# A decoder layer: x for the linear layer loaded in 32x32 blocks and turned by VectorE, with the first normalisation folded into centred weights and a factor per row

**Profile.** The page is one execution under the profiler, slowest core; times in us unless marked ns, Lnnn a source line. Parts: engine busy times, 40 slices in busy tenths (PEclk is TensorE's granted clock), DMA queues, the critical chain, the costliest instruction groups (busy, mean ns, idle before and its releaser), DMA issues.

```text
span 595.2 us, 9035 instructions
## 1 busy us (share of the span) xinstructions
PE 568.0 (95%) x2978; PEld 463.2 (78%) x2978; DVE 432.8 (73%) x765; ACT 260.2 (44%) x545; POOL 254.2 (43%) x206
## 2 busy tenths in 40 slices
PE   5989999999969999999999999999999999999993
PEld 5977889897756787878778787877878787787782
DVE  5687775827788577776867877677777768777954
ACT  4352343443566254534625444372644446262412
POOL 0163424215448328607633851753385175344113
PEclk9999999999988999999999999999999999999998
DMA  8850303061303030230202013021101302100003
GB/s 302 276 157 18 125 11 131 0 160 37 127 15 106 2 107 35 70 106 0 106 7 98 35 70 106 0 106 32 73 35 70 106 0 106 35 0 0 1 2 141
DMA packets 28810, 43.38 MB, mean 73 GB/s; under 512 B 5684, under 2 KB 14132, under 8 KB 28792
## 3 DMA queue, kind: packets, MB, share of 16 engines
q1 hardware_dynamic: 28792, 43.15, 21.7%
HBM read 33.18 MB, written 6.29 MB: 66 GB/s over the span
## 4 chain that ended last, share of the span: by engine, by line
PE 84%; DVE 7%; POOL 4%; issue 3%; ACT 1%; DMA 0%; POOLq 0%; ACTq 0%; SPq 0%; DVEq 0%
PE bank L446 24%; PE bank L447 23%; PE bank L448 23%; PE bank L633 5%; PE bank L648 4%; PE bank L452 2%; PE bank L714 1%; POOL wide_lo L1488 1%; DVE raw L1049 1%; POOL rope_tmp L1548 1%; POOL xacc L1590 1%; DVE mid_lo L1014 1%; PE bank L482 1%; POOL k_rot L1518 1%; DVE xacc L1014 1%
## 5 line engine op out<-in xcount | busy, mean ns | idle before, releaser
L769 ACT ACTIVATE rope_tmp<-bank 64x512 f32<-64x512 f32 x160 | 94.7, 592 | 124.4 <-PE bank L448 93.1
L1548 POOL TENSOR_TENSOR rope_tmp<-rope_tmp,sinT 128x512 f32<-128x512 f32 x64 | 82.3, 1297 | 112.1 <-ACT rope_tmp L769 112.1
L446 PE MATMUL bank<-wide_hi,mid_hi 128*128 128x512 f32 x320 | 125.1, 391 | 2.0 <-DVE rope_tmp L1014 1.7
L447 PE MATMUL bank<-wide_lo,mid_hi 128*128 128x512 f32 x320 | 124.5, 389 | 0.0
L448 PE MATMUL bank<-wide_hi,mid_lo 128*128 128x512 f32 x320 | 124.5, 389 | 0.0
L446 PE MATMUL bank<-xnT_hi,wide_hi 128*128 128x512 f32 x256 | 101.7, 397 | 0.3 <-POOL wide_lo L1488 0.3
L1488 POOL TENSOR_TENSOR wide_lo<-raw,wide_hi 128x512 fp32r<-128x512 f32 x64 | 88.2, 1410 | 29.8 <-ACT wide_hi L769 29.8
L448 PE MATMUL bank<-xnT_hi,wide_lo 128*128 128x512 f32 x256 | 99.8, 390 | 0.0
L447 PE MATMUL bank<-xnT_lo,wide_hi 128*128 128x512 f32 x256 | 99.8, 390 | 0.0
L1014 DVE TENSOR_TENSOR rope_tmp<-bank,cosT 128x512 f32<-128x512 f32 x80 | 55.1, 688 | 49.9 <-ACT rope_tmp L769 49.1
L769 ACT ACTIVATE mid_hi<-bank 128x512 fp32r<-128x512 f32 x65 | 33.6, 602 | 105.5 <-PE bank L648 105.5
(11 more groups left out here) (128 smaller groups left out, 831.0 us busy)
## 6 DMA issues: line engine op xcount, KB each, us to landing
raw<-in_L_xattn_Wq SPq DMA_DIRECT2D x8, 1024.0 KB, 7.2
raw<-in_L_xattn_Wo SPq DMA_DIRECT2D x8, 1024.0 KB, 5.2
v_scratch<-turned SPq DMA_DIRECT2D x16, 256.0 KB, 2.2
v_now<-v_scratch SPq DMA_DIRECT2D x8, 512.0 KB, 3.3
k_rot<-k_rot SPq DMA_DIRECT2D x7, 512.0 KB, 3.0
raw<-in_ctx SPq DMA_DIRECT2D x8, 256.0 KB, 4.1
q_mem<-in_L_xattn_Wv SPq DMA_DIRECT2D x4, 512.0 KB, 4.9
q_mem<-in_L_xattn_Wk SPq DMA_DIRECT2D x4, 512.0 KB, 5.9
```

Of the source, the lines that this page charges most:

```text
L446: pe.matmul(dst, lhs[0], rhs[0], start=first, stop=False)
L447: pe.matmul(dst, lhs[0], rhs[1], start=False, stop=False)
L769: return act.activation(dst, src, ACT.Copy)
L1548: pool.tensor_tensor(swapped[:, b, :], swapped[:, b, :], sinT[:, t * UTOK:(t + 1) * UTOK], ALU.mult).then_inc(rope_sin, 1)
```

**Starting point.**

| | us |
|---|---|
| median of 3 runs | 597.12 (595.93 to 597.38) |
| the profiled execution, its own time | 597.13 |
| its span in the trace | 595.2 |
| TensorE busy | 568.0 (95%) |
| VectorE busy | 432.8 (73%) |
| GpSimd busy | 254.2 (43%) |

**Computes.**

```python
# x (16, 64, 512), ctx (16, 64, 512), all float32
x = x + linear(layernorm(x))          # weight (512, 512), masked in 32x32 blocks, plus bias
x = x + xattn(layernorm(x), ctx, ctx) # 32 heads of 128, 8 of k and v, rotary positions, Wq, Wk, Wv, Wo
x = x + ffn(layernorm(x))             # 4 low-rank experts of rank 16, the top 2 mixed

def layernorm(x):
    m = mean(x, -1); v = var(x, -1)
    return (x - m) / sqrt(v + 1e-5)

def linear(data):
    on = mask.reshape(Nb, 32, Kb, 32).sum(axis=(1, 3)) > 0
    return einsum("bsk,nk->bsn", data, weight_of_blocks_that_are_on) + bias
```

**Patch.** x for the linear layer is loaded a second time, in pieces of 32 columns, so that each 32x32 block lies where its transpose belongs; VectorE's transpose turns the blocks into the TR bank, in place of TensorE's transposes. The raw x goes into the linear layer. The mean is dealt with by subtracting from each row of the weights its own mean; the inverse deviation multiplies the output's row as it is added to x. The statistics of pair p are taken in iteration p and no longer one ahead, and the bias is added after them. Core of the diff:

```diff
+            def load_x_blocks(p):
+                if not isinstance(p, int) or p > 0:
+                    sp.wait_ge(x_turned, 2 * p)
+                else:
+                    sp.wait_ge(tr_filled, 2)
+                for j in range(2):
+                    rows = x_rows[bass.ds((2 * p + j) * P, P), :].rearrange("(i t) (c q f) -> q t c i f", t=BLK, c=CH, f=BLK)
+                    for quad in range(P // BLK):
+                        sp.dma_start(x_blocks[quad * BLK:(quad + 1) * BLK, j, :].rearrange("t (c i f) -> t c i f", c=CH, f=BLK),
+                                     rows[quad]).then_inc(d_xb[j], 16)
...
             sp.dma_start(w_rows, w_attn.rearrange("(c p) k -> p c k", p=P)).then_inc(d_w, 16)
+            load_x_blocks(0)
             load_x(0)
...
+            load_x_blocks(1)
             store_v(1, 0)
             store_v(1, 1)
 
             with sp.Fori(1, PAIRS - 1) as p:
+                load_x_blocks(p + 1)
                 next_wv(p)
...
             def transpose_w(c):
 
-                pe.wait_ge(w_masked, 1)
+                pe.wait_ge(w_centred, CH)
...
             transpose_w(2)
             transpose_w(3)
-            transpose_norm(0, 0)
             pe.wait_ge(wv_split, 1)
...
             with pe.Fori(1, PAIRS - 1) as p:
-                transpose_norm(p, 0)
                 project_v(p, 2)
                 linear(p, 0)
...
-            transpose_norm(PAIRS - 1, 0)
             project_v(PAIRS - 1, 2)
...
+            def turn_x(p, j):
+
+                dve.wait_ge(d_xb[j], 16 * (P // BLK) * (p + 1))
+                dve.wait_ge(tr_dve, TR_W + j + 1 if isinstance(p, int) and p == 0 else TR_SETUP + 4 * p + j - 1)
+                dve.transpose(TR[j][:, :], x_blocks[:, j, :]).then_inc(x_turned, 1)
...
-            layernorm_stats(2 * norm1_index(0), 2, x_rows_of(0))
-            layernorm_apply(2 * norm1_index(0), 2, x_rows_of(0), norm1_of)
+            first_stats(0)
+            dve.wait_ge(w_masked, 1)
+            dve.tensor_reduce(w_mean[:, :], w_rows, AX.X, ALU.add).then_inc(w_step, 1)
+            dve.wait_ge(w_step, 1)
+            dve.tensor_scalar(w_mean[:, :], w_mean[:, :], 1.0 / E, None, ALU.mult).then_inc(w_step, 1)
+            dve.wait_ge(w_step, 2)
+            for r in range(CH):
+                dve.tensor_scalar(w_rows[:, r, :], w_rows[:, r, :], w_mean[:, r:r + 1], None, ALU.subtract).then_inc(w_centred, 1)
...
-                tt(rows, rows, WO[j][:, :], ALU.add).then_inc(x_added, 1)
+                dve.wait_ge(ln_rstd, 2 * norm1_index(p) + j + 1)
+                dve.scalar_tensor_tensor(out=rows, in0=WO[j][:, :], scalar=rstd_x[:, j, :], in1=rows,
+                                         op0=ALU.mult, op1=ALU.add).then_inc(x_added, 1)
...
             weight_lo(2)
             weight_lo(3)
+            turn_x(0, 0)
+            turn_x(0, 1)
             first_norm_lo(0, 0)
             rope_k(0, 1, 0)
-            dve.wait_ge(d_x[2], 16)
-            dve.wait_ge(d_x[3], 16)
-            layernorm_stats(2 * norm1_index(1), 2, x_rows_of(1))
             first_norm_lo(0, 1)
-            dve.wait_ge(tr_filled, TR_SETUP + 2)
-            layernorm_apply(2 * norm1_index(1), 2, x_rows_of(1), norm1_of)
             add_linear(0, 0)
             add_linear(0, 1)
             second_norm(0)
             second_norm_lo(0)
             rope_k(0, 1, 1)
-            for n in range(4, TILES):
+            turn_x(1, 0)
+            turn_x(1, 1)
+            for n in range(2, TILES):
                 dve.wait_ge(d_x[n], 16)
             with dve.Fori(1, PAIRS - 1) as p:
                 first_norm_lo(p, 0)
-                dve.wait_ge(tr_filled, TR_SETUP + 4 * p + 2)
-                first_norm(p + 1)
+                first_stats(p)
                 first_norm_lo(p, 1)
...
                 rope_k(p, 1, 0)
                 rope_k(p, 1, 1)
+                turn_x(p + 1, 0)
+                turn_x(p + 1, 1)
             first_norm_lo(PAIRS - 1, 0)
+            first_stats(PAIRS - 1)
...
             def add_bias(p):
                 for j in range(2):
-                    pool.wait_ge(ln_out, 2 * norm1_index(p) + j + 1)
+                    pool.wait_ge(ln_stats, 2 * norm1_index(p) + j + 1)
...
             with pool.Fori(1, PAIRS - 1) as p:
-                inverse_std(norm1_index(p + 1))
+                first_rstd(p)
                 split_wk(p)
-                add_bias(p + 1)
-                inverse_std(norm2_index(p))
+                add_bias(p)
+                second_rstd(p)
                 split_wv(p + 1)
```

More of the change, by code:

```diff
@@ L147, in decoder_layer @@
         wq_raw, wo_raw = raw[:, 0:CH, :], raw[:, CH:2 * CH, :]
-        norm1, norm2 = raw[:, 0:2, :], raw[:, CH:CH + 2, :]
+        x_blocks, norm2 = raw[:, 0:2, :], raw[:, CH:CH + 2, :]
         bias_bc = raw[:, CH + 2, :]
@@ L199, in decoder_layer @@
         rstd = sb("rstd", [P, 2, 1])
+        rstd_x = sb("rstd_x", [P, 2, 1])
+        w_mean = sb("w_mean", [P, CH])
         minus_half = sb("minus_half", [P, 1])
@@ L225, in decoder_layer @@
         d_x = [sem(f"d_x{i}") for i in range(TILES)]
+        d_xb = [sem(f"d_xb{i}") for i in range(2)]
         d_wk, d_wv, d_wq, d_wo, d_v, d_k = (sem(n) for n in ("d_wk", "d_wv", "d_wq", "d_wo", "d_v", "d_k"))
@@ L233, in decoder_layer @@
         tr_filled, tr_act, tr_dve = sem("tr_filled"), sem("tr_act"), sem("tr_dve")
+        x_turned, w_centred, w_step = sem("x_turned"), sem("w_centred"), sem("w_step")
         wo_filled, x_added = sem("wo_filled"), sem("x_added")
@@ L261, in decoder_layer @@
         TR_STAGE1 = TR_SETUP + 4 * PAIRS
+        TR_TURNED = TR_SETUP + 2 * PAIRS
         QK_K = UNITS
@@ L269, in norm1_index @@
         def norm1_index(p):
-            return 0 if isinstance(p, int) and p == 0 else 2 * p - 1
+            return 2 * p
         def norm2_index(p):
-            return 2 * PAIRS - 1 if isinstance(p, int) and p == PAIRS - 1 else 2 * p + 2
+            return 2 * p + 1
         def linear_x(p, j):
@@ L394, in _ @@
                 store_v(p + 1, 1)
-            sp.wait_ge(tr_filled, TR_SETUP + 4 * (PAIRS - 1) + 2)
+            sp.wait_ge(x_turned, 2 * PAIRS)
             load_wq(0)
@@ L414, in _ @@
             load_v(0, True)
-            sp.wait_ge(tr_filled, TR_STAGE1)
+            sp.wait_ge(tr_filled, TR_TURNED)
             sp.wait_ge(small_turned, 2)
@@ L535, in project_k0, with transpose_norm @@
                 project_k_tile(0, n // 2, n % 2)
-            def transpose_norm(p, second):
+            def transpose_norm(p):
                 for j in range(2):
[L539 to L543, removed]
+                    pe.wait_ge(ln_out, 2 * p + j + 1)
+                    pe.wait_ge(tr_dve, TR_SETUP + 4 * p + j + 1)
+                    transpose_tile(TR[j], norm2[:, j, :]).then_inc(tr_filled, 1)
             def linear(p, j):
@@ L571, in _ @@
             project_v(1, 1, tiles=(1,))
-            transpose_norm(0, 1)
+            transpose_norm(0)
             with pe.Fori(1, PAIRS - 1) as p:
-                transpose_norm(p, 0)
                 project_v(p, 2)
@@ L580, in _ @@
                 project_k(p, 0)
-                transpose_norm(p, 1)
+                transpose_norm(p)
                 project_k(p, 1)
@@ L682, in _ @@
                 if h == 2:
-                    transpose_norm(PAIRS - 1, 1)
+                    transpose_norm(PAIRS - 1)
                 project_q(0, 0, h, new_wq=0)
@@ L832, in first_norm_hi @@
             def first_norm_hi(p, j):
-                act.wait_ge(tr_filled, TR_SETUP + 4 * p + j + 1)
+                act.wait_ge(x_turned, 2 * p + j + 1)
                 hi = linear_x(p, j)[0]
@@ L845, in second_norm_hi @@
                 for j in range(2):
-                    act.wait_ge(tr_filled, TR_SETUP + 4 * p + 2 + j + 1)
+                    act.wait_ge(tr_filled, TR_SETUP + 2 * p + j + 1)
                     copy(tok_tile(xnT_hi, 2 * p + j), bank_chunks(TR[j])).then_inc(tr_act, 1)
@@ L975, in ffn_copy_xT @@
                 for n in tiles:
-                    act.wait_ge(tr_filled, TR_STAGE1 + n + 1)
+                    act.wait_ge(tr_filled, TR_TURNED + n + 1)
                     if n >= UTILES:
@@ L1043, in layernorm_stats, with first_stats @@
                     dve.tensor_scalar(var_eps[:, j, :], mean_var[:, j, 1:2], EPS, None, ALU.add).then_inc(ln_var, 1)
[L1045 to L1054, removed]
             def x_rows_of(p):
                 return lambda j: xacc[:, bass.ds(2 * p + j, 1), :].rearrange("p o e -> p (o e)")
[L1059 to L1066, removed]
+            def first_stats(p):
+                layernorm_stats(2 * norm1_index(p), 2, x_rows_of(p))
+            def turn_x(p, j):
+                dve.wait_ge(d_xb[j], 16 * (P // BLK) * (p + 1))
+                dve.wait_ge(tr_dve, TR_W + j + 1 if isinstance(p, int) and p == 0 else TR_SETUP + 4 * p + j - 1)
+                dve.transpose(TR[j][:, :], x_blocks[:, j, :]).then_inc(x_turned, 1)
             def ctx_lo(n):
@@ L1151, in add_linear @@
```

(37 more changed lines are left out.)

**Forecast.** From 30 to 138 us TensorE was taken to set the pace, idle only where VectorE hands over late. Terms +4.7 + 0.2 - 2.1 = +2.8 us on 597.1; forecast 599.8 us, range 597.0 to 603.8.

**Effect.** Slower: a run takes 1.2% more time than it did.

| | before | after |
|---|---|---|
| median, us | 597.13 (595.93 to 597.38) | 603.36 (602.83 to 604.80) |
| span of the profiled execution, us | 595.2 | 602.8 |

By the medians the kernel is 6.2 us slower. The ratio over all runs is 1.0116, with a 95% interval of 1.0096 to 1.0136, which is 5.7 to 8.1 us. The median lies inside the forecast's range, at its upper end, and the change is over twice the 2.8 us that were forecast.

A forecast was written before the change was run, and what follows sets the result against it.

The forecast's parts named there:

- The first linear matmul comes 4.7 us later: First linear layer, pairs 0 and 1: centring delays the rotation and, with VectorE's turns, costs 2.4 to 6 us, likeliest 4.7.
- the subtractions may take 1.5 us each beside GpSimd: Weight centring on VectorE: four subtractions, 0.42 us each alone, 1.5 us each beside GpSimd, before the rotation of k.
- The load's place costs little, since some of it hides behind the centring: First 30 us: pieces of x and SyncE's eight more issues a pair precede the next weights; partly hidden, no size given.
- Pair 1 adds 0.2 us: Pair 1: without its transposes TensorE only waits for the turn behind the rotation, about 0.2 us more.
- Pairs 2 and 3 give back 2.1 us: Pairs 2 and 3: VectorE turns x long before the linear layer asks, taking 2 x (0.87 + 0.2) = 2.1 us off.
- the switch: TensorE, pairs 2 and 3: 0.2 us saved per pair besides the 0.87 us of its eight transposes.
- The strongest way to end faster: the setup's waits are absorbed, 594.1 us: Setup: queued TensorE work absorbs waits, all 32 transposes with switches are won: 597.1 - 4.1 + 1.1; chance of faster 0.16.

**Why the prediction was right in its direction and wrong in its size.**

The forecast was 2.8 us slower; the kernel became 6.2 us slower. The main cause is that the change puts two new chains ahead of TensorE's start on the linear layer, the block load with its 9.1 us of issues on SyncE's queue and the centring of the weights with 4.2 us on VectorE, and reorders the lists of VectorE and GpSimd so that two more waits of TensorE open later. With x loaded as plain rows in place of the blocks and without centring the kernel took 600.2 us against 603.4; with two orders changed as well (VectorE's turns of pair 1 ahead of the last rotation of pair 0, GpSimd's split of the last Wk ahead of the inverse deviations) it took 594.9 us, under the 597.1 of before, by 0.5 to 2.8 us as the ratio has it. These two kernels compute another linear layer and only price the parts. The complete kernel with the two orders changed took 600.0 us, still slower than before. The steps of the forecast that failed are those of the pairs: pair 1 was to add 0.2 us and added 2.0, and pairs 2 and 3 were to give back 2.1 us and gave nothing.

The times below are counted from the first store of v in each trace. The forecast's own parts add to 2.8 us, and with 597.1 us to 599.9; it said 599.8.

- **The first linear matmul comes 4.7 us later.** It came 4.8 us later. The sum was right, in part by luck, and the path only in part. The rotation began 2.6 us later; the twelve matmuls behind it took 4.6 us in place of 3.0, as the clock had fallen to its lower level; the stretch from them to the linear layer grew by 0.6 us. The lowered clock was not in the forecast at all. The forecast had the centring and the turns alone on the path and spoke of the block load as partly hidden. In fact the two ran side by side: the centring ended at 38.6 us of the span, and the rotation began at 40.3, when ScalarE had got past Wv, issued at 31.9 us instead of 24.5. Taking away the centring alone gave 603.1 us, loading plain rows alone 602.2, both 600.2. That the subtractions may take 1.5 us each beside GpSimd did not come about either: with Wv late, GpSimd was idle and they took 0.42 us.

- **The load's place costs little, since some of it hides behind the centring.** Moving the block load behind the weights gave 603.3 us, no gain. But it isn't hiding alone: GpSimd then worked beside the centring, which took 7.0 us in place of 4.2. It began 15.5 us behind the first store of v; by an estimate from these rows it would at 4.2 us have let the rotation begin 0.5 us later than before, in place of the 3.4 us measured.

- **Pair 1 adds 0.2 us.** This step failed. It added 2.0 us (from +4.8 at the first linear matmul to +6.8 at pair 1's second transposes). The wait for the turn behind the rotation was foreseen as a trade against the transposes, and it was 2.5 us long; not foreseen was that the clock then falls to its lower level, by the clock shares 1.4 us. In the two kernels whose clock did not fall there (the later block load, plain rows alone) the same pair added 0.7 us. With the turns put ahead of the rotation, in the kernel with plain rows and no centring, the wait was 0.6 us, the clock stayed up and the pair gave 0.5 us back.

- **Pairs 2 and 3 give back 2.1 us.** This step failed too: they gave back nothing (+6.8 at pair 1's second transposes, +6.8 at the first q matmul). Pair 2 gave 0.9 us, the price of its eight transposes; the 0.2 us that the forecast added to each pair for the switch did not show. Pair 3 took it back: the inverse deviations of the last pair stand ahead of the split of Wk in GpSimd's list and wait for statistics that are now taken one iteration later, and TensorE waits 1.4 us for the split. The moved statistics were read from the diff and not followed into GpSimd's order. Without that wait the pairs gave 1.8 us, from -0.6 to -2.4 us, with plain rows and no centring, and as much in the complete kernel.

- **The strongest way to end faster: the setup's waits are absorbed, 594.1 us.** It didn't come in this kernel. That the run in which the block load, the centring and the two orders were all put aside reached 594.9 us is no proof of that way: its first linear matmul came only 0.1 us earlier than before, so the setup's waits weren't absorbed, and its gain came from pairs 1 to 3. What it shows is that the transposes are worth something once nothing else is charged.

**What to carry to other kernels.**

Before work is moved off the bound engine, follow every list that the diff reorders, the transfer queue and GpSimd's among them, to the next thing that the bound engine waits for; here two orders cost 3.4 us in the complete kernel, as much as the 3.5 us of transposes were worth. Two new costs that run side by side must be taken away together before either is judged: each alone gave at most 1.2 us here, both 3.1. Of a second load in small pieces the issues are to be counted as well as the bytes, as they hold back what is listed behind them; but moving it alone gained nothing here, since what it had held back then met the centring.

**What the runs showed of the hardware.**

- In the kernel after, a transfer of 64 KB in pieces of 128 bytes took 0.64 to 0.91 us to issue, and one of the eight 3.53 us, against 0.5 us for one of 256 KB in rows. From 20 to 30 us the DMA engines moved 168 GB/s at a busy share of 0.72, where the kernel before moved 323 GB/s at 1.01: 233 against 320 GB/s for a full share. With x loaded as plain rows at the same place it was 344 GB/s at 0.99. The Trainium skill, "DMA: Bandwidth & Descriptors", section "Specifications", has 512 bytes as the least transfer for line rate; the trace agrees in direction.
- Subtractions of 128x512 on VectorE took 0.42 us each with GpSimd idle. In the kernel with the later block load the two beside GpSimd's work took 1.4 and 1.5 us, and the two after its end 0.47 us each. The Trainium skill, "SBUF — State Buffer", section "SBUF: two separate sides", says that GpSimd and certain VectorE operations (in a two-port mode, or with two inputs in SBUF) share a port pair that one of them holds for a whole instruction while the other waits; these rows fit that, though no run here isolated it.
- The clock is not settled by a wait alone. Behind the same wait of 2.5 us in pair 1 it fell to 0.5 in the kernel after, without centring, and with plain rows and no centring; it stayed at 1.00 with the later load and with plain rows alone. Those two had a longer wait of 5.3 us for the centred weights, and the lower level during or behind that one. Why the clock then did not fall behind the wait in pair 1 stays open.
